# Decay differences of a state-space scan: from bf16 products on TensorE to GpSimd subtractions of fp32 rows

**Trace summary.** The page is one execution under the profiler, slowest core; times in us unless marked ns, Lnnn a source line. Parts: engine busy times, 40 slices in busy tenths (PEclk is TensorE's granted clock), DMA queues, the critical chain, the costliest instruction groups (busy, mean ns, idle before and its releaser), DMA issues. The chain is left out here.

```text
span 3099.1 us, 52266 instructions
## 1 busy us (share of the span) xinstructions
PE 2935.0 (95%) x16968; PEld 2252.1 (73%) x16968; DVE 1857.1 (60%) x3164; ACT 1785.8 (58%) x3121; POOL 994.8 (32%) x956
## 2 busy tenths in 40 slices
PE   3499999999999999999999996799999999999997
PEld 3377777777777777777777765588888888888875
DVE  4266767767667666667667663355555555555555
ACT  1277677777777776777777761344444444344443
POOL 0235344444445354353444352220211102011003
PEclk9699999999999999999999996899999999999998
DMA  1301001111111110111010000110101101011000
GB/s 64 95 31 50 30 24 46 31 31 37 38 32 43 31 42 26 31 53 31 29 39 31 29 2 25 55 43 20 47 20 34 41 20 41 20 41 34 20 28 31
DMA packets 57819, 109.57 MB, mean 35 GB/s; under 512 B 24705, under 2 KB 30209, under 8 KB 57601
## 3 DMA queue, kind: packets, MB, share of 16 engines
q1 hardware_dynamic: 57600, 106.78, 10.9%
HBM read 100.92 MB, written 5.83 MB: 34 GB/s over the span
## 5 line engine op out<-in xcount | busy, mean ns | idle before, releaser
L729 DVE SCALAR_TENSOR_TENSOR hs<-pj,cw,hs 128x511 f32<-128x511 f32 (+2 forms) x384 | 287.4, 748 | 157.1 <-ACT hs L659 147.9
L1322 ACT ACTIVATE probs<-a_s,nmax 128x128 f32<-128x128 f32 (+3 forms) x256 | 135.2, 528 | 382.0 <-DVE nmax L1359 381.3
L822 POOL TENSOR_TENSOR yb<-hst,cf 128x512 f32<-128x512 f32 x128 | 138.9, 1086 | 585.2 <-ACT hst L692 578.8
L73 PE MATMUL pj<-xh,whs_h 128*128 128x512 f32 x512 | 228.9, 447 | 51.2 <-POOL whs_l L815 41.4
L765 DVE TENSOR_TENSOR M<-M,cbm 128x512 f32<-128x512 f32 x256 | 240.4, 980 | 6.2 <-ACT M L701 4.5
L73 PE MATMUL ob<-wo_h,gh 128*128 128x512 f32 x512 | 232.9, 455 | 3.5 <-issue 2.0
L697 ACT ACTIVATE M<-lb 128x512 f32<-128x512 f32 x256 | 152.6, 596 | 118.7 <-PE lb L594 118.1
L755 DVE TENSOR_TENSOR xdt<-tb,cf 128x512 f32<-128x512 f32 x128 | 88.5, 692 | 214.2 <-issue 174.4
L75 PE MATMUL pj<-xh,whs_l 128*128 128x512 f32 x512 | 205.1, 401 | 0.0
L74 PE MATMUL pj<-xl,whs_h 128*128 128x512 f32 x512 | 203.7, 398 | 0.0
L837 POOL TENSOR_TENSOR yb<-yb,sgate 128x512 f32<-128x512 f32 x128 | 177.6, 1388 | 78.1 <-DVE yb L775 65.4
(11 more groups left out here) (286 smaller groups left out, 8353.6 us busy)
## 6 DMA issues: line engine op xcount, KB each, us to landing
raw<-in_scan_pieces SPq DMA_DIRECT2D x96, 512.0 KB, 3.3
araw<-in_attention_pieces SPq DMA_DIRECT2D x64, 512.0 KB, 3.3
nrow<-scratch_n_row SPq DMA_DIRECT2D x384, 2.0 KB
raw<-in_bc_pieces SPq DMA_DIRECT2D x16, 256.0 KB, 2.6
scratch_coef<-coef SPq DMA_DIRECT2D x1, 2112.0 KB, 9.6
cf<-scratch_coef SPq DMA_DIRECT2D x16, 132.0 KB, 2.2
x_raw<-in_xT SPq DMA_DIRECT2D x1, 2048.0 KB, 7.8
acc<-in_x SPq DMA_DIRECT2D x1, 2048.0 KB, 14.0
```

What stands on the lines that cost most here:

```text
L73: pe.matmul(out, sh, mh, start=first and i == 0, stop=False)
L729: dve.scalar_tensor_tensor(out[:, shift:], bank[:, 0:SEQ - shift], w[:, 3 - shift:4 - shift], out[:, shift:], ALU.mult, ALU.add).then_inc( ...
L822: pool.tensor_tensor(yb[i % 4][:, :, :], hst[i % 2][:, :, :], coef(half, SKIP, 0), ALU.mult).then_inc(skip_ready, 1)
L1322: act.activation(probs[i % NZ][:, :], sb_[i % 2][:, 0:width], ACT.Exp, bias=nmax[:, i:i + 1], accum_out=rsum[:, i:i + 1]).then_inc(s_read[ ...
```

**Starting point.**

- time, median of 3 runs: 3101.55 us (3100.39 to 3102.17)
- profiled execution: its own time: 3100.85 us
- profiled execution: span: 3099.1 us
- TensorE busy: 2935.0 us, 95% of the span
- VectorE busy: 1857.1 us, 60%
- ScalarE busy: 1785.8 us, 58%
- GpSimd busy: 994.8 us, 32%
- DMA traffic: 109.57 MB, mean 35 GB/s

**Task.**

```python
A_dt = (dt * A).reshape(b, nc, CHUNK, H).transpose(0, 3, 1, 2)
A_cum = jnp.cumsum(A_dt, axis=-1)
L = jnp.exp(_segsum(A_dt))          # exp(A_cum[l] - A_cum[s]) for s <= l, else 0
Y_diag = jnp.einsum('bzlhn,bzshn,bhzls,bzshp->bzlhp', Cc, Bc, L, xch)
```

**Modification.** The prologue no longer splits S into three bf16 parts with their negatives; it stores S as fp32 rows, and S by token as a further kind of coefficient. In the scan one DMA a step spreads the rows of 8 heads over all 128 partitions, and GpSimd subtracts from them the column of S for each head, straight into `M`. ScalarE's Relu then works in place on `M`. The bank `lb` is gone, as are the tiles `nrow` and their setting up. The slots of all engines but the DMA queue are dealt anew.

```diff
-DT, DT_DECAY, FROM_START, WHOLE, SKIP = range(5)
-NCF = 4 * NT * HH + HH
+DT, DT_DECAY, FROM_START, WHOLE, SUM, SKIP = range(6)
+NCF = 5 * NT * HH + HH
...
-                step(dve.tensor_copy(half(T["rest"], i), bank(tr[i])))
-            step(dve.tensor_copy(part[:, 0, 0, :, :], T["rest"][:, :, :]))
-            step(dve.tensor_tensor(T["rest2"][:, :, :], T["rest"][:, :, :], part[:, 0, 0, :, :], ALU.subtract))
-            step(dve.tensor_copy(part[:, 0, 1, :, :], T["rest2"][:, :, :]))
-            step(dve.tensor_tensor(part[:, 0, 2, :, :], T["rest2"][:, :, :], part[:, 0, 1, :, :], ALU.subtract))
-            for i in range(3):
-                step(dve.tensor_scalar(part[:, 1, i, :, :], part[:, 0, i, :, :], -1.0, None, ALU.mult), "part")
+                step(dve.tensor_copy(half(T["rest"], i), bank(tr[i])), "rest")
             dve.wait_ge(functions, DECAY_MADE)
             step(dve.tensor_copy(slots(DT), grouped(T["dt"])))
+            step(dve.tensor_copy(slots(SUM), grouped(T["Ssum"])))
...
-            sp.wait_ge(vstep, done_at["part"])
-            for i in range(3):
-                sp.dma_start(D["s_row"][i].rearrange("t h l -> h t l"), part[:, 0, i, :, :]).then_inc(stored, 16)
-                sp.dma_start(D["n_row"][i].rearrange("t h l -> h t l"), part[:, 1, i, :, :]).then_inc(stored, 16)
+            sp.wait_ge(vstep, done_at["rest"])
+            sp.dma_start(D["s_row"].rearrange("t h l -> h t l"), T["rest"][:, :, :]).then_inc(stored, 16)
...
-SPLIT_SLOT = [(-6, 0), (-6, 1), (-5, 1), (-4, 1), (-1, 0), (-1, 1), (1, 0), (1, 1), (3, 1), (4, 0), (7, 0), (7, 1), (9, 0), (9, 1)]
+SPLIT_SLOT = [(-6, 0), (-6, 1), (-5, 1), (-3, 1), (-1, 0), (-1, 1), (1, 0), (1, 1), (2, 1), (4, 1), (7, 0), (7, 1), (9, 0), (9, 1)]
...
-PE_SLOT = [("decay0", 1), ("tile0", 0), ("turn", -1), ("tile", 0), ("diag", 0), ("bturn", 0), ("bc0", 0), ("decay1", 1),
-           ("off", 0), ("bc", 0), ("project0", -1), ("project", -1), ("cb", 0), ("gate0", 1), ("gate", 1), ("hturn", 1),
-           ("state", 0)]
-ACT_SLOT = [("split0", 0), ("split1", 0), ("gate", 0), ("relu0", 1), ("turn", -1), ("hturn", 0), ("tile", 0), ("square", -1),
-            ("relu1", 1), ("bc", 0), ("bturn", 0), ("decay0", 1), ("decay1", 1), ("silu", 0), ("project", -1), ("bcsilu", 0)]
-DVE_SLOT = [("state", -1), ("split0", 0), ("project", -2), ("split1", 0), ("turn", -1), ("tile", 0), ("diag", 0), ("off", 0),
-            ("cb", 0), ("bc", 0), ("decay0", 1), ("decay1", 1), ("hturn", 1), ("xdec", 1)]
-POOL_SLOT = [("split0", 0), ("split1", 0), ("hturn", 0), ("carry", 0), ("rms", -1), ("off", 0), ("gate", 0)]
+PE_SLOT = [("tile0", 0), ("tile", 0), ("bturn", 0), ("off", 0), ("diag", 0), ("bc0", 0), ("bc", 0), ("project0", -1),
+           ("project", -1), ("state", 0), ("gate0", 1), ("cb", 0), ("gate", 1), ("hturn", 1), ("turn", 0)]
+ACT_SLOT = [("split0", 0), ("turn", -1), ("split1", 0), ("hturn", 0), ("gate", 0), ("relu0", 1), ("square", -1), ("tile", 0),
+            ("relu1", 1), ("bturn", 0), ("bc", 0), ("decay0", 1), ("decay1", 1), ("silu", 0), ("project", -1), ("bcsilu", 0)]
+DVE_SLOT = [("decay0", 0), ("state", -1), ("xdec", 0), ("hturn", 0), ("decay1", 0), ("split0", 0), ("project", -2), ("turn", -1),
+            ("split1", 0), ("off", 0), ("diag", 0), ("tile", 0), ("bc", 0), ("cb", 0)]
+POOL_SLOT = [("gate", -1), ("rms", -2), ("decay0", 1), ("decay1", 1), ("split0", 0), ("hturn", 0), ("split1", 0), ("carry", 0),
+             ("off", 0)]
 SP_SLOT = [("begin", 0), ("load", 0), ("rows", 2)]
...
-        srow = [S.sb(f"srow{i}", [15, 2, 4, P], BF) for i in range(2)]
-        nrow = [S.sb(f"nrow{i}", [15, 2, P], BF) for i in range(2)]
+        srow = [S.sb(f"srow{i}", [P, HH, P]) for i in range(2)]
...
-                    after(sp, lb_ready, g, 2 * STEPS, 2 * (i - 2) + 1)
-                    gh8 = 2 * g + half_of(i)
-                    sp.dma_start(srow[i % 2][0:3, :, :, :].rearrange("r a j l -> r (a j l)"),
-                                 D["s_row"].rearrange("r t h l -> r t (h l)")[:, tile_of(i), bass.ds(gh8 * HH * P, HH * P)]).then_inc(row_full[i % 2], 16)
-                    for part in range(3):
-                        sp.dma_start(nrow[i % 2][3 + 4 * part:7 + 4 * part, :, :],
-                                     D["n_row"][part, tile_of(i), bass.ds(gh8 * HH, HH), :].rearrange("(a j) l -> j a l", a=2)).then_inc(row_full[i % 2], 16)
+                    after(sp, diff_ready, g, 2 * STEPS, 2 * (i - 2) + 1)
+                    first = (2 * g + half_of(i)) * HH * P
+                    sp.dma_start(srow[i % 2][:, :, :].rearrange("p j l -> p (j l)"),
+                                 D["s_row"].rearrange("t h l -> t (h l)")[tile_of(i):tile_of(i) + 1, bass.ds(first, HH * P)]
+                                 .broadcast_to([P, HH * P])).then_inc(row_full[i % 2], 16)
...
-                elif what in ("decay0", "decay1"):
-                    a = int(what[-1])
-                    if a == 0:
-                        after(pe, row_full[i % 2], g, STEPS // 2, i // 2, 64)
-                    after(pe, e_relu, g, 2 * STEPS, 2 * i + a - 1)
-                    pe.matmul(lb[:, :], nrow[i % 2][:, a, :], srow[i % 2][:, a, :, :].rearrange("r j l -> r (j l)"),
-                              start=True, stop=True).then_inc(lb_ready, 1)
...
-                    after(act, lb_ready, g, 2 * STEPS, n)
-                    after(act, yd_ready, g, STEPS, i - 2)
-                    act.activation(flat(M[n % 4][:, :, :]), lb[:, :], ACT.Relu).then_inc(e_relu, 1)
+                    after(act, diff_ready, g, 2 * STEPS, n)
+                    act.activation(flat(M[n % 4][:, :, :]), flat(M[n % 4][:, :, :]), ACT.Relu).then_inc(e_relu, 1)
...
-            for k in range(2):
-                pool.memset(nrow[k][:, :, :], 1.0).then_inc(consts, 1)
...
-            for part in range(3):
-                for k in range(2):
-                    pool.affine_select(out=srow[k][:, :, :, :], in_=srow[k][:, :, :, :], compare_op=ALU.not_equal, fill=1.0,
-                                       base=-(3 + 4 * part), pattern=[[0, 2], [-1, 4], [0, P]], channel_multiplier=1).then_inc(consts, 1)
-                pool.wait_ge(consts, 9 + 2 * part)
...
+                elif what in ("decay0", "decay1"):
+                    a = int(what[-1])
+                    n, half = 2 * i + a, half_of(i)
+                    after(pool, row_full[i % 2], g, STEPS // 2, i // 2, 16)
+                    after(pool, cf_full[half], g, 1, 0, 16)
+                    after(pool, yd_ready, g, STEPS, i - 2)
+                    at = (SUM * NT + tile_of(i)) * HH + 4 * a
+                    pool.tensor_tensor(M[n % 4][:, :, :], srow[i % 2][:, 4 * a:4 * a + 4, :],
+                                       cf[half][:, at:at + 4].unsqueeze(2).broadcast_to([P, 4, P]), ALU.subtract).then_inc(diff_ready, 1)
...
-SCRATCH = {"s_row": ([3, NT, H, P], BF), "n_row": ([3, NT, H, P], BF), "coef": ([2 * NG, P, NCF], F)}
+SCRATCH = {"s_row": ([NT, H, P], F), "coef": ([2 * NG, P, NCF], F)}
```

More of the change, by code:

```diff
@@ L89, in prologue @@
         A = S.sb("A", [P, H])
-        names = ("pre", "mag", "e", "u", "um1", "is1", "lnu", "dt", "am", "Ssum", "Tsum", "expo", "decay", "rest", "rest2")
+        names = ("pre", "mag", "e", "u", "um1", "is1", "lnu", "dt", "am", "Ssum", "Tsum", "expo", "decay", "rest")
         T = {name: S.sb(name, [P, NT, H]) for name in names}
         coef = S.sb("coef", [P, 2 * NG, NCF])
-        part = S.sb("part", [P, 2, 3, NT, P], BF)
         full, ones = S.sb("full", [P, P]), S.sb("ones", [P, P])
@@ L183, in _ @@
             sp.dma_start(D["coef"].rearrange("g p n -> p g n"), coef[:, :, :]).then_inc(stored, 16)
-            sp.wait_ge(stored, 16 * 7)
+            sp.wait_ge(stored, 16 * 2)
             sp.wait_ge(acc_full, 16)
@@ L351, in scan @@
         pj = [S.ps(f"pj{i}") for i in range(2)]
-        tb, lb, gb, ob = S.ps("tb"), S.ps("lb"), S.ps("gb"), S.ps("ob")
+        tb, gb, ob = S.ps("tb"), S.ps("gb"), S.ps("ob")
         yd, ya = S.ps("yd"), S.ps("ya")
@@ L362, in scan @@
                                "cb_ready", "cb_read"))
-        (gate_ready, gate_read, ht_ready, hst_ready, skip_ready, xdt_ready, xdec_ready, lb_ready, e_relu, e_ready, m_ready) = (
+        (gate_ready, gate_read, ht_ready, hst_ready, skip_ready, xdt_ready, xdec_ready, diff_ready, e_relu, e_ready, m_ready) = (
             S.sem(s) for s in ("gate_ready", "gate_read", "ht_ready", "hst_ready", "skip_ready", "xdt_ready", "xdec_ready",
-                               "lb_ready", "e_relu", "e_ready", "m_ready"))
+                               "diff_ready", "e_relu", "e_ready", "m_ready"))
         (off_ready, off_read, state_ready, state_read, yd_ready, y0_ready, yadd_done, gated, carry_ready, gb_ready, gh_ready,
@@ L515, in stages @@
                 elif what == "rows":
-                    if is0(g) and i < 2:
-                        sp.wait_ge(consts, 13)
-                    after(sp, lb_ready, g, 2 * STEPS, 2 * (i - 2) + 1)
```

(19 more changed lines are left out.)

**Estimate beforehand.** The prediction took TensorE to bound the scan: 3101.5 - 79 (products) - 8 (prologue) = 3014 us, with some 5 us left for new stalls, giving 3019 us, range 2998 to 3062.

**Effect.** Faster: a run takes 3.1% less time than it did.

The changed kernel takes 3003.73 us (median of 4 runs, 3001.98 to 3006.13), against 3100.97 us for the kernel before beside it (3100.31 to 3102.17). That is 97 us less; the ratio is 0.9687, with a 95% interval of 0.967 to 0.9703. The profiled execution has a span of 3000.4 us, 98.7 us less than before.

What follows compares the result with a forecast made beforehand.

Steps and rivals of the forecast that it cites:

- TensorE bounds the scan, so what leaves it shortens the scan: Mid-scan TensorE is busy for all of 300 us; work removed there shortens the stage unless another engine takes over.
- The price of a product, 0.31 us, 79 us in all: Scan: each removed decay product holds TensorE's stream 0.31 us until the next matmul; 256 of them are 79 us.
- Prologue, 7 to 9 us: Before the scan: without casts, subtractions and six transposing stores, the coefficients' store starts some 7 us earlier; 7 to 9 us gained.
- GpSimd takes the work at next to no cost: Scan: 256 added GpSimd subtractions, 2.2 to 2.6 us a step, lie off the path; GpSimd rises from 45% to some 63%.
- VectorE's product may be slowed: Scan: VectorE's product on the same tiles, 975 ns on average, may slow further, but VectorE has 30% to spare.
- Some 5 us for new stalls: Scan: some 5 us left for TensorE stalls, as the subtraction waits in GpSimd's fixed order among gate, skip and split.

**Why the prediction was right, and which terms were off.**

The prediction was 3019 us (2998 to 3062), faster; the measured time is 3003.73 us against 3100.97 us. The direction, the cause and the range held. Three terms were off: the price of a product by some 23 to 27 us, the prologue by some 3 us, and 7 us in later stages were not in the sum. In the first two the forecast gave too small a gain, by some 26 us together, while stalls and later stages took some 9 us more than the forecast gave them; without these the time would have been about 2994 us, under the range, so that the range held is in part luck.

**TensorE bounds the scan, so what leaves it shortens the scan: right, and the main cause.** TensorE was busy for 299.9 of 300 us before and for 298.2 us after. With only the way to the differences changed and the slots as before, a step fell from 13.509 to 12.683 us, the scan from 1753.96 to 1652.27 us, and the kernel took 2996.12 us. With two matmuls a step of the removed shape put back into the changed kernel, waiting for nothing and feeding nothing, it took 3113.14 us, 109.4 us more. So the gain is TensorE's time in 256 small products, not a shorter chain of waits and not the new order.

**The price of a product, 0.31 us, 79 us in all: the step that missed.** It was read as the time from the start of a product to the start of the next matmul, which leaves out what the product does to the matmuls around it. By the kernel before and the one with the new way and the old slots, a product was worth (13.509 - 12.683) / 2 = 0.41 us, 106 us over 256 products and 101.7 us by the length of the whole scan; put back in the new slots it cost 0.45 us. It also starts late behind the matmul ahead of it (0.32 us after a projection's matmul, where projections follow each other at 0.23 us), and the first float32 matmul of `off` behind it holds the stream for 0.53 us in place of 0.43. Place by place it added 0.50 us behind `gb`, 0.51 us ahead of the `ya` of `off`, and 0.32 us ahead of the diagonal product, which starts 0.31 us behind the projection ahead of it even without a product between them. The reason is its 15 rows: with 128 rows and the same type the same extra matmuls cost 0.21 us each (3054.02 us). Which step inside TensorE makes 15 rows dear is open; the loads show only that the next matmul's load is recorded 0.22 us ahead of it behind a 128-row product and not behind a 15-row one. The right reading would have been the distance over several matmuls around the product, less what the same matmuls take without it.

The Trainium skill says in "TensorE: Matmul & The Clock Gate", Part 3, that a weight load is pulled ahead of matmuls in flight when it targets a row group that does not conflict, or the background weight buffer, and then that loads overlap only when the row group differs. The trace bears out the first sentence for full loads: 128-row loads start 0.22 us ahead of their matmul, under a 128-row matmul, which the second sentence would exclude; the measurement decides.

**Prologue, 7 to 9 us: mis-sized, 11.4 us.** The coefficients' store came 7.6 us earlier, as read. The rest is GpSimd: its setting up of the row tiles ran to 99.9 us and held up the first weight splits, which came at 88.6 us instead of 100.0. The prediction named this setting up, but gave it no time of its own. The other kernels with this prologue have their first matmul of the scan at 97.3 to 98.8 us, so 11.4 us is the upper end of 9.4 to 11.4.

**GpSimd takes the work at next to no cost: right.** The subtraction takes 1.13 us, and GpSimd rose from 45% to 64% in the middle of the scan (63% was forecast). With each subtraction done twice the kernel took 3033.29 us: 2.3 us more GpSimd work a step cost 0.27 us a step on average. In ten of a group's 16 steps it cost nothing (0.03 us at most); the cost lies in the steps around the change from one group to the next, where GpSimd then also paused some 3 us at the loop's branch, and in the one step where TensorE waited for GpSimd's split of the weights. What of it is the work and what the pause is open.

**VectorE's product may be slowed: it was not, and would not have mattered.** It went from 975 to 866 ns. With the new way and the old slots it went to 1252 ns, and the step was no longer for it.

**Some 5 us for new stalls: about right in size, wrong in place.** With the old slots the scan is 7.4 us shorter than with the new ones, and a step takes the same to 0.01 us. So the new order gives nothing in the steady part and costs some 7 us, mostly in the last 15 steps (185.3 against 179.9 us). The forecast blamed the subtraction in GpSimd's order, but ScalarE waited for it 0.2 us in all. Of the 10.4 us that TensorE stands idle between 300 and 1500 us (0.5 us before, 4.7 us with the old slots), 6.5 us end with VectorE's split of the output weights `wo_l`, and none with the subtraction:

```profile
PE ob L73 <- DVE wo_l L715: 6.5, 6, 1.1
...
PE pj L73 <- issue: 3.9, 6, 0.9
```

**Not seen at all: the stages after the scan take 6.9 us more.** Their source is unchanged. Counted from the end of the scan, TensorE reaches the attention loop within 0.3 us of the kernel before, falls 1.2 to 1.5 us further behind in each of six passes, and makes up about 1 us at the end. In the same six passes ScalarE stands still at the loop's backward branch. In the changed kernel:

```profile
2078.91 0.60 ACT L1289 ACTIVATE vals_h<-a_pj 128x512 fp32r<-128x512 f32 x1 [2.02 <-PE a_pj L75]
2081.61 1.06 ACT L1281 ACTIVATE wq_h<-araw 128x1024 fp32r<-128x1024 f32 x1 [2.10 <-issue]
```

and the same two in the kernel before, where there is no pause:

```profile
2184.30 0.60 ACT L1311 ACTIVATE vals_h<-a_pj 128x512 fp32r<-128x512 f32 x1 [2.02 <-PE a_pj L75]
2184.82 1.07 ACT L1303 ACTIVATE wq_h<-araw 128x1024 fp32r<-128x1024 f32 x1
```

TensorE then waits once each time for an operand that VectorE makes; these are its waits in the changed kernel between 1965 and 2800 us, where the kernel before has none in the same stage:

```profile
PE a_mo L1249 <- DVE pT_l L1343: 5.9, 6, 1.0
```

In total: prologue -11.4 us, products -101.7 us, slots +7.4 us, after the scan +6.9 us, which is -98.8 us against the -98.7 us between the spans. The products are the main cause.

**What to carry to other kernels.**

Price a small matmul on a full TensorE by the time of a stretch of several matmuls with and without it, not by the distance to the next one alone: here 15 rows with 512 columns held the stream for 0.41 to 0.45 us, twice what 128 rows took. When TensorE is the limit, a difference of broadcast rows was cheaper as a DMA and a GpSimd subtraction; with GpSimd 64% busy TensorE stayed within 1% of full, and with 81% a step took 0.27 us more, nearly all of it where one group of heads gives way to the next. There may be a simpler way to a good part of the gain: with 128 rows the two extra matmuls cost 50.3 us in place of 109.4 us, so filling up the rows of the kernel before to 128 might have saved some 59 us. That is an estimate from these two runs, and no run tried it. After a change to the order of work, compare the old order with the new work before crediting the order.

**What the runs showed of the hardware that was not expected.**

- A bf16 matmul with 15 rows costs more of TensorE's stream than one with 128 rows and the same 512 columns: 0.45 against 0.21 us. The records of the matmuls themselves are alike (0.39 us); only the distances and the weight loads show it. In float32r with 15 rows it was 0.56 us. Place by place the 15 rows in bf16 cost 0.32 to 0.51 us and the 128 rows 0.21 to 0.23 us.
- ScalarE paused about 2.4 us (2.35 to 2.62) between the backward branch and its next instruction, in six passes of the attention loop, and in every kernel here with the new way to the differences; the kernel before took 0.2 us there. The instructions of that loop are the same, and only their place in the program moved. At the backward branch of the loop over groups VectorE paused 2.7 to 3.3 us in every kernel, the one before included, ScalarE up to 2.9 us in the changed one and 0.4 us before, and GpSimd 2.8 to 3.2 us only where each subtraction is done twice. The Trainium skill says in "Runtime: NRT & Kernel Launch", Instruction fetch mechanics, that a taken branch whose target is outside the fetched window makes the engine wait for a fetch. The pauses fit that, but no run here isolated it.
- The same two engines on the same tiles took 866 or 1252 ns on average for one VectorE product, with the new and the old slots. The work is the same and only what runs beside it differs; whether GpSimd's share of it is the cause was not tested.
